# Paired heads on the two partition halves in an f32r attention, with the rope operand kept once per sequence and W2 mixed during the first sequences

**Trace summary.** One profiled execution on the slowest core, in us unless ns is written; L12 is line 12 of the kernel. 1 busy time (PEld: TensorE's weight loads), 2 busy tenths in 40 slices (PEclk: granted clock), 3 DMA queues, 4 the chain that ended last, 5 costly groups with the idle time before them and its releaser, 6 DMA issues.

```text
span 816.9 us, 12521 instructions
## 1 busy us (share of the span) xinstructions
PE 795.7 (97%) x4324; PEld 547.8 (67%) x4324; DVE 515.7 (63%) x926; ACT 456.1 (56%) x854; POOL 386.3 (47%) x299
## 2 busy tenths in 40 slices
PE   5899999999999999999999999999999999999997
PEld 4465555655655655655655654479898898988987
DVE  2878878778778778778778776663534334343342
ACT  3256777677677677676677687752424234241331
POOL 4283556556556656556556651554333414234111
PEclk9769999999999999999999999999999999999999
DMA  5422322322322422421422424010110000001010
GB/s 185 130 66 82 95 66 95 106 63 86 106 62 87 106 62 88 106 67 56 106 62 62 106 61 176 22 27 8 33 33 0 32 0 32 30 3 32 0 33 26
DMA packets 44113, 53.00 MB, mean 65 GB/s; under 512 B 13896, under 2 KB 25416, under 8 KB 44064
## 3 DMA queue, kind: packets, MB, share of 16 engines
q1 hardware_dynamic: 43552, 51.75, 21.8%
q10 hardware_dynamic: 512, 0.62, 0.3%
HBM read 16.39 MB, written 4.47 MB: 26 GB/s over the span
## 4 chain that ended last, share of the span: by engine, by line
PE 91%; DVE 4%; POOL 1%; DMA 1%; ACT 1%; SPq 1%; issue 0%; POOLq 0%; ACTq 0%; DVEq 0%
PE ps L500 29%; PE ps L616 17%; PE ps L608 15%; PE ps L526 15%; PE ps L676 11%; PE ps L506 2%; PE ps L561 2%; DVE maxima L957 1%; DMA wmod_sb<-wmod 1%; DVE rope_s L969 1%; DVE trig L968 1%; DVE kv L971 1%; ACT probs L754 1%; DMA stack<-parts 0%; PE ps L565 0%
## 5 line engine op out<-in xcount | busy, mean ns | idle before, releaser
L957 DVE TENSOR_REDUCE maxima<-ps 128x1 f32<-128x512 f32 x512 | 319.6, 681 | 85.6 <-PE ps L608 85.3
L754 ACT ACTIVATE probs<-ps 128x512 f32<-128x512 f32 x512 | 272.0, 608 | 107.6 <-PE ps L616 107.5
L616 PE MATMUL ps<-stack 97*128 97x512 f32 x512 | 216.6, 427 | 1.1 <-ACT probs L754 1.1
L608 PE MATMUL ps<-stack 96*128 96x512 f32 x512 | 209.9, 417 | 3.5 <-DVE maxima L957 1.9
L616 PEld LDWEIGHTS ps<-stack 97*128 97x128 f32 x512 | 97.1, 191 | 129.3 <-ACT probs L754 65.7
L526 PE MATMUL ps<-probs,v_ones 128*32 128x512 f32 x1024 | 136.4, 605 | 0.0
L804 ACT ACTIVATE silu_sb<-ps 128x512 f32<-128x512 f32 x64 | 38.2, 597 | 162.0 <-PE ps L500 161.9
L1084 POOL CAST stack<-rope_rows 48x4096 fp32r<-48x4096 f32 (+1 forms) x32 | 113.1, 3544 | 23.7 <-DMA rope_rows<-r_hi 23.2
L608 PEld LDWEIGHTS ps<-stack 96*128 96x128 f32 x512 | 100.2, 197 | 29.0 <-DVE maxima L957 10.5
L1006 DVE TENSOR_TENSOR hid<-ps,silu_sb 128x512 f32<-128x512 f32 x64 | 44.2, 690 | 97.4 <-PE ps L500 90.3
L1061 POOL TENSOR_TENSOR h_lo<-h_raw,h_hi 128x512 fp32r<-128x512 f32 x32 | 40.9, 1286 | 88.1 <-ACT h_hi L699 87.8
(11 more groups left out here) (114 smaller groups left out, 996.2 us busy)
## 6 DMA issues: line engine op xcount, KB each, us to landing
stack<-parts SPq DMA_DIRECT2D x190, 128.0 KB, 2.8
x<-x_in SPq DMA_DIRECT2D x8, 512.0 KB, 4.2
attn<-pv_sb SPq DMA_DIRECT2D x32, 128.0 KB
inv<-inv_dram SPq DMA_DIRECT2D x16, 256.0 KB
out<-x SPq DMA_DIRECT2D x7, 512.0 KB, 3.1
gate_now<-gates_dram SPq DMA_DIRECT2D x16, 128.0 KB, 3.7
wmod_sb<-wmod SPq DMA_DIRECT2D x1, 1024.0 KB, 10.0
w_raw<-w2t SPq DMA_DIRECT2D x1, 1024.0 KB, 5.8
```

The costliest lines, as they stand in the source:

```text
L608: nc.tensor.matmul(ps[:, MAXB + max_turn[at], :], stack[mg][0:MROW, j, 0, qt * P:(qt + 1) * P], stack[mg][0:MROW, j, 1, :], start=True, st ...
L616: nc.tensor.matmul(ps[:, SCB + sc_turn[at], :], stack[g][0:MROW + 1, j, 1, kt * P:(kt + 1) * P], stack[g][0:MROW + 1, j, 0, :], start=True ...
L754: nc.scalar.activation(probs[:, s % 2, j, :], ps[:, SCB + sc_turn[J * s + j], :], ACT.Exp, scale=SCALE).then_inc(exp_done, 1)
L957: nc.vector.tensor_reduce(out=maxima[mg % 2][:, qt, j:j + 1], in_=ps[:, MAXB + max_turn[at], :], axis=AX.X, op=ALU.max).then_inc(max_free, 1)
```

**Old kernel.**

| | before |
|---|---|
| median of 3 runs | 817.43 us |
| the profiled execution, its own time | 818.84 us |
| its span in the profile | 816.9 us |
| TensorE busy | 795.7 us (97%) |
| VectorE busy | 515.7 us (63%) |
| ScalarE busy | 456.1 us (56%) |
| GpSimd busy | 386.3 us (47%) |
| TensorE in the chain of waits | 91% |

**Reference program.**

```python
# 8 sequences of 512 tokens, DIM 256, 16 heads of 16; FFN hidden width 1024
mod = (silu(c) @ wmod).reshape(8, 6, 1, 256)          # sa, ca, ga, sb, cb, gb
ga, gb = (sign(g) * maximum(abs(g), 0.25) for g in (ga, gb))
h = layernorm(x) * (1 + ca) + sa
kv = h @ w_kv_down                                     # 64 wide
k_c, v_c = kv @ w_kv_up_k, kv @ w_kv_up_v              # 16 heads of 16
q_c = h @ w_q_down @ w_q_up
q = concat([q_c, rope(h @ w_q_rope)])                  # the rope part is the same for all heads
k = concat([k_c, rope(h @ w_k_rope)])
attn = softmax(q @ k.T / sqrt(32)) @ v_c               # per head, 512 x 512 scores
x = x + ga * (attn @ w_out)
h = layernorm(x) * (1 + cb) + sb
hidden = fwht(silu(h @ W1.T) * (h @ W3.T))             # Walsh-Hadamard over 1024
out = x + gb * (hidden @ W2.T)                         # the kernel transforms W2 instead of hidden
```

**Change tried.** Heads 0 and 2 of a group lie on partitions 0 to 63, heads 1 and 3 on 64 to 127, so a stack holds two heads per half. The content product of a tile has 63 rows (64 with the maximum), of which 48 carry content, one the maximum, and the rest are zeros; the 48 rope rows lie in a buffer of their own, once for each half, and a second product adds them in the same PSUM bank. The order of the products in a step alternates between halves, and the tasks and `prob_v` stand between such groups. GpSimd no longer copies rope rows. The maxima of a group are transposed in one instruction in place of four. W2 is loaded at the start, mixed behind the first sequence's projections, and its butterflies and split are GpSimd's, in sequences 0 to 3.

```diff
     PART = 2 * HD
-    CONTENT_AT = 3 * HD
-    MROW = CONTENT_AT + 3 * HD
+    HALF = P // 2
+    MROW = HALF - 1
+    PAIRS = J // 2
+    ORDER = (1, 3, 0, 2)
...
-        rope_rows = sb("rope_rows", [3 * HD, 2, S], f32r)[:, :, :]
+        rope = [sb(f"rope{i}", [P, 2, S], f32r) for i in range(2)]
-        maxima = [sb(f"maxima{i}", [P, TT, J]) for i in range(2)]
-        neg_max = sb("neg_max", [J, S], f32r)
+        maxima = [sb(f"maxima{i}", [P, J * TT]) for i in range(2)]
+        neg_max = sb("neg_max", [J * TT, P], f32r)
...
+        w2_hi, w2_lo = sb("w2_hi", [P, HT, D], f32r), sb("w2_lo", [P, HT, D], f32r)
...
+        *stack, probs, parts, v_ones, w2_raw, w2_mix = layer(
+            *((f"stack{g}", [P, 2, PAIRS, S], f32r) for g in range(NG)), ("probs", [P, 2, J, S], f32),
+            ("parts", [P, DT, 4, S], f32r), ("v_ones", [P, TT, HEADS, HD, 2], f32),
+            ("w2_raw", [P, HT, D], f32), ("w2_mix", [P, HT, D], f32))
...
+        def sc_place(n, s, j):
+
+            return (TILES * n + J * s + j) % 3
+
+        def max_place(n, u, at):
+
+            return MAXB + (TILES * n + J * u + at) % 3
...
             which = ((Q_HI, K_HI), (Q_HI, K_LO), (Q_LO, K_HI))[part][side]
-            return (stack[g][CONTENT_AT + part:CONTENT_AT + 3 * HD:3, :, side, :],
+            return (stack[g][part:P:4, side, :, :],
                     parts[J * HD * (g % 2):J * HD * (g % 2 + 1), g // 2, which, :])
 
...
+        def rope_part(n, part, side, half):
+
+            at = HALF * half + HD * part
+            return (rope[n % 2][at:at + HD, side, :], ROPE_PARTS[part][side][HD * side:HD * (side + 1), :])
+
+        rows_of = lambda j, count: slice(HALF * (j % 2), HALF * (j % 2) + count)
+        max_row = lambda g: stack[g][MROW:P:HALF, 0, :, :]
+        W2_BANKS = ((SCB + 2, lo_done, 3), (PVB, lo_done, 4), (SCB + 1, mod_sb, 4), (SCB, v_evac, 2))
         TRANSPOSE_AT = 4
         TAIL_OUT_AT = HT - 2
...
             sp.dma_start(wmod_sb[:, :, 2 * D:6 * D], wmod_rows[:, :, 2 * D:6 * D]).then_inc(wmod_b, 16)
             sp.dma_start(x[:, 1, :, :], x_in[1].rearrange("(t p) d -> p t d", p=P)).then_inc(x_second, 16)
+            sp.wait_ge(w_lo_done, 1)
+            sp.dma_start(hada[:, :], hada_in).then_inc(hada_sb, 16)
+            sp.dma_start(w2_raw[:, :, :], w2t.rearrange("(t p) d -> p t d", p=P)).then_inc(w_loaded[2], 16)
 
             def move(to, source, signals):
...
             def stage_rope(n, sides):
 
                 wait(sp, rlo_done, n + 1)
-                wait(sp, rope_copied[NG - 1], n)
-                for part, sources in enumerate(ROPE_PARTS):
+                wait(sp, sc_full, TILES * (n - 1))
+                for part in range(3):
                     for a in sides:
-                        move(rope_rows[HD * part:HD * (part + 1), a, :], sources[a][a * HD:(a + 1) * HD, :], rope_staged)
+                        for half in range(2):
+                            move(*rope_part(n, part, a, half), rope_staged)
...
             def load_ones(g):
 
-                sp.dma_start(stack[g][MROW:MROW + 1, :, 1, :].bitcast(f32),
-                             v_ones[0:1, :, :, :, :].rearrange("p t h d o -> p (t h d o)")).then_inc(ones_set, 16)
+                sp.dma_start(stack[g][MROW:P:HALF, 1, :, :].bitcast(f32),
+                             v_ones[0:2, 0:2, :, :, :].rearrange("p t h d o -> p (t h d o)")).then_inc(ones_set, 16)
...
                 if k.ffn:
-                    sp.wait_ge(sc_full, TILES * k.b + J * TT)
-                    sp.dma_start(w2_raw[:, :, :], w2t.rearrange("(t p) d -> p t d", p=P)).then_inc(w_loaded[2], 16)
-                if k.ffn:
-                    sp.wait_ge(stack_loaded[NG - 1], LOADED * B)
+                    sp.wait_ge(w2_split, DT)
                     sp.dma_start(w3_raw[:, :, :], w3t.rearrange("(t p) h -> p t h", p=P)).then_inc(w_loaded[1], 16)
                     sp.dma_start(w1_raw[:, :, :], w1t.rearrange("(t p) h -> p t h", p=P)).then_inc(w_loaded[0], 16)
                 if k.kinds == FIRST:
                     sp.wait_ge(consts, 2)
-                    for g in range(NG - 1):
+                    sp.wait_ge(rows_cleared, NG)
+                    for g in range(NG):
                         load_ones(g)
...
                     wait(pe, max_free, TILES * nb + J * TT * (n + 1))
-                    for t in range(TT):
-                        last = nc.tensor.transpose(ps[0:J, bank, t * P:(t + 1) * P], maxima[n % 2][:, t, :], ident)
-                elif name[:2] == "fw":
-                    pe.wait_ge(hada_sb, 16)
-                    pe.wait_ge(w_loaded[2], 16)
-                    last = nc.tensor.matmul(ps[:, bank, :], hada[:, :], w2_raw[:, :, :].rearrange("p t d -> p (t d)")[:, n * S:(n + 1) * S],
-                                            start=True, stop=True)
+                    last = nc.tensor.transpose(ps[0:J * TT, bank, 0:P], maxima[n % 2][:, :], ident)
                 else:
                     wait(pe, attn_lo_done, DT * k.b)
                     last = project_out(bank, n)
                 last.then_inc(misc_full, 1)
 
+            def mix_w2(i):
+
+                bank, semaphore, count = W2_BANKS[i]
+                pe.wait_ge(semaphore, count)
+                pe.wait_ge(hada_sb, 16)
+                pe.wait_ge(w_loaded[2], 16)
+                nc.tensor.matmul(ps[:, bank, :], hada[:, :], w2_raw[:, :, :].rearrange("p t d -> p (t d)")[:, i * S:(i + 1) * S],
+                                 start=True, stop=True).then_inc(fw_full, 1)
+
             def body(k):
                 if k.kinds == SECOND:
+                    pe.wait_ge(fw_scaled, FW)
                     pe.wait_ge(ones_set, 16 * NG)
                     pe.wait_ge(consts, 2)
...
                         pe.wait_ge(gate_sb, 1)
                         later_modulation()
...
-                    def max_tile(j):
+                    if k.kinds == FIRST and s >= STEPS - FW:
+                        mix_w2(s - (STEPS - FW))
+
+                    def content_max(j):
                         n, mg, qt = ahead
-                        if qt == 0 and j == 0:
+                        at = ORDER.index(j)
+                        if qt == 0 and at == 0:
                             wait(pe, stack_loaded[mg], LOADED * (n + 1))
-                            wait(pe, rope_copied[mg], n + 1)
-                        if k.kinds == FIRST and (mg, qt, j) == (0, 0, J // 2):
-                            pe.wait_ge(rope_half, 1)
-                        at = J * (TT * mg + qt) + j
-                        tile = TILES * n + at
-                        wait(pe, max_free, tile + (1 - max_ago[at]))
-                        nc.tensor.matmul(ps[:, MAXB + max_turn[at], :], stack[mg][0:MROW, j, 0, qt * P:(qt + 1) * P],
-                                         stack[mg][0:MROW, j, 1, :], start=True, stop=True).then_inc(max_full, 1)
-
-                    def score_tile(j):
+                            wait(pe, rope_staged, STAGED * (n + 1))
+                        u = TT * mg + qt
+                        wait(pe, max_free, TILES * n + J * u + at - 2)
+                        rows = rows_of(j, MROW)
+                        nc.tensor.matmul(ps[:, max_place(n, u, at), :], stack[mg][rows, 0, j // 2, qt * P:(qt + 1) * P],
+                                         stack[mg][rows, 1, j // 2, :], start=True, stop=False)
+
+                    def rope_max(j):
+                        n, mg, qt = ahead
+                        rows = rows_of(j, 3 * HD)
+                        nc.tensor.matmul(ps[:, max_place(n, TT * mg + qt, ORDER.index(j)), :], rope[n % 2][rows, 0, qt * P:(qt + 1) * P],
+                                         rope[n % 2][rows, 1, :], start=False, stop=True).then_inc(max_full, 1)
+
+                    def content_score(j):
                         if kt == 0 and j == 0:
                             wait(pe, max_loaded, 16 * (NG * k.b + g + 1))
-                        at = J * s + j
-                        wait(pe, exp_done, TILES * k.b + (at + 1 - sc_ago[at]))
-                        nc.tensor.matmul(ps[:, SCB + sc_turn[at], :], stack[g][0:MROW + 1, j, 1, kt * P:(kt + 1) * P],
-                                         stack[g][0:MROW + 1, j, 0, :], start=True, stop=True).then_inc(sc_full, 1)
-
-
-                    for j, tile in ((0, max_tile), (0, score_tile), (1, max_tile), (1, score_tile), (2, max_tile),
-                                    (2, score_tile), (3, max_tile), (3, score_tile)):
-                        if (j, tile) == (2, score_tile):
-                            for name in k.at(s):
-                                task(k, name)
-                            if s > 0 and k.cur:
-                                prob_v(k.b, s - 1)
-                            if s == 0 and k.prev:
-                                prob_v(k.b - 1, STEPS - 1)
-                        if ahead if tile is max_tile else k.cur:
-                            tile(j)
```

(158 more changed lines are left out.)

27 lines of the change are left out of this document (5 added, 22 removed), and 6 rows, old and new, of the table TASKS.

**Predicted.** TensorE was taken to bound the kernel, with nine tenths of the chain of waits. Terms: 817.4 + 25 (shape) + 13 (trailing halves) - 12 (transposes) - 4 (W2), about 839 us; predicted 838 us, range 804 to 890.

**After the run.** The kernel now needs 7.9% more time.

The changed kernel takes 880.86 us (median of 4 runs, 879.17 to 886.4), against 817.75 us before: the ratio is 1.0785, with a 95% interval of 1.0736 to 1.0834. It is 63 us slower; 21 us were forecast.

What follows compares the result with a forecast made beforehand.

Steps and rivals of the forecast that it cites:

- the halves overlap: In the attention tiles on TensorE, neighbouring products on opposite partition halves were expected to run in parallel, adding about zero.
- the 240 us of serial products: Attention tiles: if the two products ran one after the other, 1,024 extra slots of 0.24 us, about 240 us more.
- So the tiles themselves stay at about zero: Attention on TensorE: 1,024 tiles become two overlapping products each, with about zero time added.
- Changes of shape, forecast at 25 us: Full-height tasks between half-height groups, in about 110 steps, at 0.2 us or a little more each: 25 us added.
- 13 us more for trailing halves: Each half-height group ends with its second half trailing by perhaps 0.1 us, in 128 steps: 13 us added.
- the forecast's 110 steps: The steps, about 110, in which full-height tasks stand between half-height groups and pay for changes of shape.
- The savings, forecast at 16 us: Work removed: 12 us for maximum transposes and 3 to 4 us for W2 products of the last sequence.
- the 12 us for the transposes of maxima: Three of four maximum transposes removed: three quarters of the 2% that their line has in the chain, 12 us.
- The 3 to 4 us for the four W2 products of the last sequence: Four W2 products leave the last sequence, removing 3 to 4 us.
- GpSimd's rope copies lay off the chain: The rope copies on GpSimd were taken to lie off the chain of waits; no term in the sum.
- The start, put at zero: The start of the kernel was expected to change by zero.
- the 801 us of the prediction's own faster case: Shape changes between full and half height cost nothing and halves keep step; only removals count: about 801 us; faster, chance 0.27.

**Why the prediction was wrong in size.**

The measured outcome first: 63 us slower. 49 us come with the half height itself (880.9 us, against 832.0 us when the same tiles run in the same order as two full-height products of half the columns), and 15 us with tiles whose two products run in pairs (832.0 against 816.8 us with single full-height products). The new order of a step (9 us) and the savings (10 us) cancel. By the lengths of steps in which nothing waits, some 36 of the 49 us are changes of shape: the stream going from half-height products (48 to 64 rows, on one half of the partitions) to products of another shape, or back. What the forecast left out are the waits for PSUM banks, some 33 us of the 63. A slot here is the 0.24 us that TensorE's stream gives to a product of 512 columns; a bank is one of the three PSUM banks that maximum tiles, and again score tiles, rotate through; a step ends and begins with the probability product.

- **That the halves overlap** was right. In the trace two products on opposite halves start within 0.01 us of each other and the next two 0.23 us later; TensorE's busy time grew by 52 us, not by the 240 us of serial products. The Trainium skill, "TensorEngine Tiling (Array Packing)", Key Properties, says that different tiles can load weights and multiply in parallel; the trace agrees.
- **"So the tiles themselves stay at about zero"** is the step that failed. It holds for TensorE's slots and not for the banks. Two tiles that share two slots both finish at the end of them, so each holds one of three banks for longer before its reader can begin, and the new order puts three maximum tiles together where they alternated with scores. In the prediction there was no term for either. Measured apart: the order in the old kernel took 9.3 us (827.2 us), the pairing 15.1 us (832.0 against 816.8 us), a little of it in the stream itself. In the changed kernel halving what VectorE and ScalarE read took a sequence from 69.0 to 65.9 us, so at least 3.1 of the 7.9 us that a sequence gained are such waits. In all they come to some 33 us, an estimate: the 63 us, less 36 us of shape and 4 us of start, plus the 10 us saved.
- **Changes of shape, forecast at 25 us, with 13 us more for trailing halves**, came to some 36 us, near the sum of the two by luck. A step with a full-height task (a projection or a transpose of the activations) and no wait is longer by 0.32 to 0.40 us (with the first transpose of activations 3.51 to 3.84 us). There are 79 such tasks in the steps that have score tiles; at 0.36 us that is 28 us. The other 31 of the forecast's 110 steps transpose maxima and pay about 0.26 us, 8 us in all: the next tile starts 0.20 us behind the transpose and not 0.03 us as between full-height products, and the transpose itself starts 0.09 us late. So the number of steps was right, the price of 0.2 us or a little more was too low at 0.33 us, and the halves do not trail: the probability product starts 0.32 us behind the last half-height pair and 0.33 us behind a full-height product (281.31 to 281.63 and 253.00 to 253.33 us). The Trainium skill, "TensorEngine Tiling (Array Packing)", Key Properties, says that a change of tiling mode drains TensorE; the trace agrees, with 0.09 us ahead of the first product and 0.1 us in its slot.
- **What is left of the 49 us**, beside these 36 us and 4.6 us at the start, is some 8 us. The trace shows a source for them: when one tile of a half-height pair waits for its bank, its partner goes on without it, and its second product later runs alone. In the step without a task such a tile starts 3.02 us into the step and needs 0.65 us more; a single full-height product that starts after the same wait, at 2.97 us, needs 0.43 us. That this is all of the 8 us is not shown.
- **The savings, forecast at 16 us**, were 10 us (827.2 us in the old kernel with the new order, 816.8 us in the new kernel with full-height tiles), and this difference holds every part of the change but the halves. Of the 12 us for the transposes of maxima, 0.8 us a sequence came: two of the four steps with a transpose fell from 3.73 to 3.42 us, the other two from some 3.52 to 3.40 us only, since a wait for a bank stands behind their transpose. The 3 to 4 us for the four W2 products of the last sequence had no row behind them; its steps with these products are some 2 us shorter in all.
- **That GpSimd's rope copies lay off the chain** agrees with the runs: GpSimd's busy time fell by 92 us, and all that the change saves, these copies among it, is the 10 us above.
- **The start, put at zero**, is 3.8 us longer. In it no score tile stands beside a maximum tile, and a maximum tile alone runs its two products one after the other (content at 32.45, rope at 32.88 us, at a granted clock of 0.50); its share was not tested. With the same pairing in full-height products the first probability product came at 53.7 us, 4.6 us sooner, with the granted clock a little higher there too (0.54 and 1.00 from 32 to 40 and from 40 to 48 us, against 0.50 and 0.93), so not all of the 4.6 us need be the halves.

The forecast range, 804 to 890 us, held the time, but its lower end lay above the 801 us of the prediction's own faster case. The centre, 838 us, had the slots' time and the changes of shape, and nothing for the banks.

**What to carry to other kernels.**

Splitting the array in halves adds no throughput where a full-height product did the same work. Each tile that becomes two half-height products keeps its cost but finishes later, and every neighbour of another shape cost about 0.2 us at its boundary here; so count the boundaries, and put together what has one shape. A wait in the middle of a pair also breaks the pair, and its second products then run alone. When two or three banks rotate between TensorE and its readers, count for every tile how long its bank is held, from its first product to the end of its reader, not only the slots: a reordering that leaves the slots alone can cost 1 to 3% in waits (9 us of 818 and 25 us of 881 here).

**What the runs showed of the hardware.**

- Two products with 48 to 64 rows on opposite partition halves, into two PSUM banks, run in the time of one (0.23 to 0.24 us for 512 columns), and a second one accumulates in the same bank without a gap.
- A product of 256 columns at full height takes 0.12 us of the stream, with its own weight load, so cutting one of 512 in two was nearly free on TensorE: steps in which nothing waits are 0.03 to 0.07 us longer for sixteen such products, and most of the 2 us more in a sequence (63.4 us) are waits for banks.
- One 128x128 transpose costs a full-height stream little (the next product starts 0.03 us behind it and takes 0.1 us more), and a half-height stream about 0.26 us beyond that.
- At the start the granted clock falls to 0.50 in every kernel (1.2 of 2.4 GHz), after a stretch in which TensorE was partly idle (from 28 to 32 us it was busy for 2.18 us before the change and 0.57 us after it), and it came back at different times. The stretches 32 to 40, 40 to 48 and 48 to 60 us of the changed kernel, and of the one with halved maxima (the column before DMA share is the clock):

```profile
32.00:40.00 8.00, 8.00 (x20) 4.03 (x18) 5.33 (x12) 0.40 (x1) 3.11 (x4) 0.50 0.79 184
40.00:48.00 8.00, 7.95 (x31) 3.85 (x27) 5.58 (x9) 1.98 (x4) 4.47 (x7) 0.93 0.53 139
48.00:60.00 12.00, 11.25 (x63) 5.83 (x64) 9.51 (x16) 7.15 (x12) 1.86 (x2) 1.00 0.00 1
```
```profile
32.00:40.00 8.00, 6.98 (x18) 3.95 (x18) 3.50 (x12) 0.00 (x0) 2.13 (x3) 0.50 0.83 203
40.00:48.00 8.00, 8.00 (x20) 3.93 (x20) 2.53 (x7) 1.19 (x2) 3.20 (x4) 0.50 0.70 170
48.00:60.00 12.00, 11.94 (x44) 6.14 (x45) 5.07 (x13) 3.95 (x7) 2.81 (x4) 0.78 0.00 1
```

With it the first probability product comes 4.7 us later (58.3 and 63.0 us), so a comparison of steady states goes by the length of a sequence.
